# Spreading an attention stage's side jobs: projections every fourth step, softplus behind a later projection

## The chip, the cores and the metric

One core of one Trainium2 chip runs the whole kernel. The metric is device time in microseconds, the median of several executions. TensorE multiplies matrices, VectorE and GpSimd work elementwise, ScalarE evaluates functions such as the exponential, and SP issues DMA transfers. Each engine runs its own list of instructions in order and waits on semaphores that the others raise.

## What is computed

Four sequences of 1024 tokens, 256 wide, go through attention with 16 heads of 16, a residual sum and a layer norm, and then a mixture of 8 experts (each token goes to 2 of them, up to a capacity of 640 slots, the hidden layer is 1024 wide), a second residual sum and a second layer norm. The attention is particular in its queries and keys:

```python
q_mag = jax.nn.softplus(q)
k_mag = jax.nn.softplus(k)
q_embed = jnp.stack([q_mag * jnp.cos(qp), q_mag * jnp.sin(qp)], axis=-1).reshape(B_, H, S_, 2 * D)
k_embed = jnp.stack([k_mag * jnp.cos(kp), k_mag * jnp.sin(kp)], axis=-1).reshape(B_, H, S_, 2 * D)
scores = jnp.einsum('bhsd,bhtd->bhst', q_embed, k_embed) / D ** 0.5
attn = jax.nn.softmax(scores, axis=-1)
out = jnp.einsum('bhst,bhtd->bhsd', attn, v)
```

## The kernel before

It has two blocks one after the other, `attention` and `experts`. The change is all in the first.

**Steps.** Attention runs over 16 groups, each of 4 heads of one sequence (4 groups to a sequence), and a group is 16 steps: two halves of 512 queries times 8 tiles of 128 keys. So there are 256 steps, numbered through. In a step TensorE does 12 matmuls of scores (`scores`, L683: each of 4 heads in three terms, since the fp32 operands are split in a high and a low part) into two of three PSUM buffers `spsum`; ScalarE turns each buffer into probabilities with one exponential of 128 x 1024 (L520); and TensorE multiplies the probabilities of the step before with the values (`values`, L707) into `opsum`. Scores of a step may start when the buffer three halves back has been exponentiated. Every 8 steps VectorE copies `opsum` away (`read_outputs`, L939), and TensorE's first values of the next 8 steps wait for that copy. `sums` then takes reciprocals of the softmax sums in two parts, 2 and 6 steps later, and GpSimd normalises behind the second part.

**Jobs.** All other work of TensorE is cut into jobs, put by hand at steps by `misc_schedule` (negative steps come before attention). A job's matmuls stand between a step's scores and its values, and write one shared PSUM bank, `misc`; a job may start when VectorE has read out the job before it (`begin`, `read_out`).

- `qk`: one unit, a quarter of the queries and keys of two groups (a pair of groups, c): 4 fp32 matmuls of 512 columns. VectorE copies the result to `raw` and -|raw| to `soft`; ScalarE makes an Exp and a Ln of it (`softplus`, L488 and L489) one step later; VectorE and GpSimd multiply with the angles and split the result (`split_unit`, `split_rest`) two steps later, and it is stored to DRAM. SP loads it as `stacks` one group ahead (`fill`).
- `norms`, `count`: a bound on the scores. GpSimd squares the unit (L410), a 128 x 128 bf16 matmul sums over each head, VectorE takes the largest (L822), and a flag per pair tells whether the group needs a slower form with row maxima (it doesn't with these inputs). All of TensorE, VectorE and SP read the flag before a group.
- `v`: values of the next sequence. `project`: the output projection of the sequence just finished, whose operand `aT` SP gathers from the normalised outputs (`gather_heads`, L356); VectorE adds it to `res`, the residual, which SP has loaded (L380), and takes the statistics of the layer norm.
- `turn`, `router`, `place`: transposes, the router, and the places of the tokens in the expert slots. Behind `place`, GpSimd writes the tokens out with two indirect DMAs per tile (`scatter`, L430). `TAIL` holds these steps counted from the end of the sequence.

**The queue of SP in the last group.** SP's list is fixed: gather of block 29, then a wait until all scatters of the third sequence have landed, then the load of `res` for the fourth, then the gather of block 30. The first projection of the fourth sequence stands at step 255 and needs the gathers up to block 30.

After step 255 come the rest of the fourth sequence in two halves, a barrier, and `experts`.

## Time and profile before

| | us |
|---|---|
| runs, median of 3 (lowest, highest) | 1163.32 (1161.23, 1166.64) |
| the profiled execution's own time | 1165.94 |
| its span, first to last instruction | 1164.1 |
| TensorE busy with matmuls | 964.4 |
| VectorE busy | 689.8 |
| ScalarE busy | 647.6 |
| GpSimd busy | 435.5 |

The mean granted clock of TensorE over the span is 0.907 of full speed. Attention's steps run from 53.5 us to about 754; before them lies the prologue, and behind them, to about 824, the tail of the fourth sequence. "PE" in a profile is TensorE, "PEld" its weight loads, "ACT" ScalarE, "DVE" VectorE and "POOL" GpSimd.

### The profile page before, as it was taken

The numbers are of one execution on the slowest core, as the hardware profiler recorded it, in microseconds if no ns is written. First come the engines' busy times: TensorE is split into PE (matmuls) and PEld (weight loads), VectorE is DVE, ScalarE is ACT, GpSimd is POOL, SyncE is SP. The second block draws the span as 40 slices with busy tenths as digits, with TensorE's granted clock in tenths as the row PEclk, the third lists the DMA queues.
The fourth block names the chain that finished last, engine by engine and source line by source line (L and its number), as shares of the span: only waits on it lengthen the run. The fifth ranks groups of instructions, "written<-read, shape, count | busy, mean of one in ns | idle before, by whom it ended". The sixth has DMA issues, their size and how long they took to land. (4 is left out here: it accounts for less than half of the span.)

```text
span 1164.1 us, 19340 instructions
## 1 busy us (share of the span) xinstructions
PE 964.4 (83%) x7589; PEld 543.4 (47%) x7589; DVE 689.8 (59%) x1119; ACT 647.6 (56%) x750; POOL 435.5 (37%) x294
## 2 busy tenths in 40 slices
PE   4499999999998998998999988941588898889870
PEld 2233333433433433433434422331488898889870
DVE  5846375477585377586268551374367656775536
ACT  1177977767787776776776777800213331333224
POOL 1454062152077053068044042035144544445321
PEclk8799999999999999999999998955688988899885
DMA  5476343042363342343333232101534343342228
GB/s 195 162 232 218 119 150 130 31 152 76 119 218 117 113 150 78 119 163 135 122 106 122 78 127 92 46 23 35 171 97 109 67 94 92 106 109 27 23 36 277
DMA packets 67094, 134.94 MB, mean 116 GB/s; under 512 B 8467, under 2 KB 40148, under 8 KB 66224
## 3 DMA queue, kind: packets, MB, share of 16 engines
q1 hardware_dynamic: 47520, 84.55, 21.7%
q0 software_dynamic: 19472, 49.04, 14.6%
q8 instruction: 62, 1.02, 0.4%
q14 instruction: 40, 0.33, 0.1%
HBM read 71.95 MB, written 61.95 MB: 115 GB/s over the span
## 5 line engine op out<-in xcount | busy, mean ns | idle before, releaser
L520 ACT ACTIVATE prob<-spsum 128x1024 f32<-128x1024 f32 x512 | 492.6, 1021 | 172.1 <-PE spsum L683 157.5
L707 PE MATMUL opsum<-prob,val 128*17 128x512 f32 x2048 | 274.9, 609 | 10.6 <-DVE oraw L939 10.2
L683 PE MATMUL spsum<-area_q 32*128 32x512 f32 x1536 | 142.0, 436 | 19.0 <-ACT prob L520 9.6
L683 PE MATMUL spsum<-stacks 32*128 32x512 f32 x1536 | 137.0, 433 | 5.9 <-ACT prob L520 5.3
L683 PEld LDWEIGHTS spsum<-area_q 32*128 32x128 f32 x1536 | 73.3, 187 | 141.1 <-ACT prob L520 78.2
L441 POOL TENSOR_TENSOR onorm<-oraw,oden 128x512 f32<-128x512 f32 x32 | 42.1, 1316 | 252.9 <-DVE oden L946 252.5
L683 PEld LDWEIGHTS spsum<-stacks 32*128 32x128 f32 x1536 | 73.5, 186 | 124.2 <-ACT prob L520 77.1
L410 POOL TENSOR_TENSOR square<-raw 128x512 bf16<-128x512 f32 x32 | 60.3, 1883 | 173.4 <-DVE raw L793 173.2
L946 DVE RECIPROCAL oden<-oden 128x256 f32<-128x256 f32 x64 | 112.2, 1753 | 2.2
L1121 POOL DMA_INDIRECT sum_scratch<-eo,add_idx x40 | 62.1, 1553 | 132.4 <-ACT eo L1210 132.4
L1201 ACT ACTIVATE hraw<-hp,b 128x640 f32<-128x640 f32 x64 | 50.9, 795 | 84.5 <-DVE hid L1283 46.4
L1177 PE MATMUL yp<-area_q,hid 128*128 128x256 f32 x480 | 76.6, 317 | 15.4 <-DVE hid L1283 15.4
L1210 ACT ACTIVATE eo<-biased,gate 128x256 f32<-128x256 f32 x40 | 20.4, 510 | 123.6 <-DVE biased L1296 123.6
L430 POOL DMA_INDIRECT dispatched<-res,scatter_idx x64 | 67.4, 1054 | 51.7 <-DVE scatter_idx L929 34.0
L1283 DVE TENSOR_TENSOR hid<-hraw,hid 128x640 fp32r<-128x640 f32 x64 | 82.5, 1290 | 2.2
L707 PEld LDWEIGHTS opsum<-prob,val 128*17 128x17 f32 x2048 | 34.4, 95 | 104.8 <-ACT prob L520 64.8
L1177 PE MATMUL yp<-w2s,hid 128*128 128x256 f32 x480 | 72.3, 309 | 12.5 <-DVE hid L1283 12.5
L412 POOL TENSOR_TENSOR area_s<-emb,area_s 128x1024 fp32r<-128x1024 f32 x32 | 75.6, 2362 | 16.9 <-DVE area_s L804 16.9
L1177 PEld LDWEIGHTS yp<-area_q,hid 128*128 128x128 f32 x480 | 68.5, 218 | 20.1 <-DVE hid L1283 20.1
L1281 DVE CAST hid<-hraw 128x640 fp32r<-128x640 f32 x64 | 58.7, 918 | 31.7 <-ACT hraw L1201 13.0
L1177 PEld LDWEIGHTS yp<-w2s,hid 128*128 128x128 f32 x480 | 65.8, 211 | 16.4 <-DVE hid L1283 16.3
L939 DVE COPY oraw<-opsum 128x512 f32<-128x512 f32 x32 | 22.1, 691 | 82.5 <-PE opsum L707 76.9
(168 smaller groups left out, 1198.4 us busy)
## 6 DMA issues: line engine op xcount, KB each, us to landing
split_scratch<-area_s POOLq DMA_DIRECT2D x56, 512.0 KB
stacks<-split_scratch SPq DMA_DIRECT2D x32, 512.0 KB
area_k<-in_w SPq DMA_DIRECT2D x16, 1024.0 KB, 7.5
area_q<-split_scratch SPq DMA_DIRECT2D x28, 512.0 KB, 5.3
dispatched<-blank POOLq DMA_DIRECT2D x1, 5300.0 KB, 23.6
rows<-dispatched SPq DMA_DIRECT2D x8, 662.5 KB, 4.2
xT<-in_xT SPq DMA_DIRECT2D x4, 1024.0 KB, 8.6
res<-in_x SPq DMA_DIRECT2D x4, 1024.0 KB, 8.3
```

Of the source, the lines that this page charges most:

```text
L410: pool.tensor_tensor(square[:], raw[:], raw[:], ALU.mult).then_inc(s_square, 1)
L412: pool.tensor_tensor(split[u % 2][:, 1], emb[:], split[u % 2][:, 0].bitcast(F32), ALU.subtract).then_inc(s_split, 1)
L430: pool.indirect_dma_start(disp_d, bass.IndirectOffsetOnAxis(ap=scatter_idx[:, k, t:t + 1], axis=0), res[:, t, :], None, bounds_check=SLOTS ...
L520: act.activation(prob[u % NPB][:], spsum[u % NSB][:].rearrange("p a n -> p (a n)"), ACT.Exp, scale=HD ** -0.5).then_inc(s_exp, 1)
L683: ins = pe.matmul(spsum[u % NSB][:, j % 2, :], kst[par][rows, a, P * kt:P * (kt + 1)], qst[par][rows, b, cols], start=i == 0, stop=i == 2 ...
L707: ins = pe.matmul(opsum[32 * j:32 * j + HD + 1, :], val[b % 2][:, kt, h0 + j, :], prob[(2 * s + j // 2) % NPB][:, HALF * (j % 2):HALF * (j ...
L946: tell(dve.reciprocal(half, half), s_sums)
L1121: pool.indirect_dma_start(sum_d, bass.IndirectOffsetOnAxis(ap=add_idx[e % 2][:, t:t + 1], axis=0), eo[e % 2][:, t, :], None, bounds_check= ...
L1177: ins = pe.matmul(yp[n % 2][:, 0:DIM], hids[:, a, m, P * t:P * (t + 1)], w2s[e % 2][:, b, m, :], start=m == 0 and i == 0, stop=m == HK - 1 ...
L1201: act.activation(hraw[n % NH][:].rearrange("p (h n) -> p h n", h=2), hp[n % 2][:, :, 0:CH], ACT.Gelu, bias=b1[:, e, m:m + 1]).then_inc(s_g ...
L1281: dve.tensor_copy(hids[:, 0, m], hraw[n % NH][:]).then_inc(s_hhi, 1)
L1283: dve.tensor_tensor(hids[:, 1, m], hraw[n % NH][:], hids[:, 0, m].bitcast(F32), ALU.subtract).then_inc(s_hid, 1)
```

## The change

Each sequence's qk, v and output projections are spread over the steps, one big job every fourth step with the qk jobs at every eighth. A unit's softplus moves from the step after its qk job to a later step that holds a big job, and its split to the step behind that (`softplus_steps`). `raw`, `soft` and `aT` become two buffers each, `square` four. The four norms jobs of a pair become one, with four matmuls of 32 columns into four strips of the bank, one row per head, and the flag is worked out from one row after a transpose. The second part of `sums` comes a step earlier. `TAIL` of the first three sequences is later: the norm at steps 30 and 31 instead of 18 and 19, the first turn at 32 instead of 22, the place at 52 instead of 36, and the scatter takes a tile every step instead of every other. SP loads the next `xT` in the first group of a sequence instead of the second.

```diff
@@ def misc_schedule
     for i in range(4):
         put(-14 + 3 * i, ("qk", 0, i))
-        put(-10 + 3 * i, ("norms", 0, i))
         put(-13 + 3 * i, ("v", 0, i))
+        put((1, 5, 9, 13)[i], ("qk", 1, i))
+    put(-1, ("norms", 0))
     put(-1, ("count", 0))
-    for grp in range(0, NG - 2, 2):
-        c, s0 = grp // 2 + 1, STEPS * grp
+    put(17, ("norms", 1))
+    put(19, ("count", 1))
+    for b in range(BATCH - 1):
+        s0 = STEPS * GROUPS * b
         for i in range(4):
-            put(s0 + (1, 5, 9, 13)[i], ("qk", c, i))
-            put(s0 + (6, 10, 14, 18)[i], ("norms", c, i))
-        put(s0 + 19, ("count", c))
-        if grp % GROUPS == 2:
-            for i in range(4):
-                put(s0 + STEPS + (4, 7, 12, 15)[i], ("v", grp // GROUPS + 1, i))
+            put(s0 + (22, 30, 38, 46)[i], ("qk", 2 * b + 2, i))
+            put(s0 + (34, 42, 50, 58)[i], ("v", b + 1, i))
+            put(s0 + (54, 62, 70, 78)[i], ("qk", 2 * b + 3, i))
+        for c, s in ((2 * b + 2, s0 + 53), (2 * b + 3, s0 + 85)):
+            put(s, ("norms", c))
+            put(s + 2, ("count", c))
...
+def softplus_steps(at):
+
+    big = sorted(s for s in at if any(job[0] in ("qk", "v", "project") for job in at[s]))
+    steps = {}
+    for s in at:
+        for job in at[s]:
+            if job[0] == "qk":
+                later = [h for h in big if s + 2 <= h <= s + TB]
+                steps[4 * job[1] + job[2]] = later[0] if later and s >= 0 else s + 1
+    return steps
...
-TAIL = [dict(project=(11, 12, 15, 16), rstd=17, norm=18, norm2=19, turn=(22, 24, 26, 27),
-             router=(23, 25, 28, 29), exp=30, top=31, place=36)] * (BATCH - 1) + [
+TAIL = [dict(project=(10, 18, 26, 28), rstd=29, norm=30, norm2=31, turn=(32, 35, 39, 43),
+             router=(33, 36, 40, 44), exp=45, top=46, place=52)] * (BATCH - 1) + [
...
+        def softplus_at(s):
+            return [u for u in sorted(soft_at) if soft_at[u] == s]
+
+        def splits_at(s):
+            return softplus_at(s - 1)
@@ def sums_at
-            s -= (2, 6)[part]
+            s -= (2, 5)[part]
@@ def gather_heads
-                if b and blk % (2 * GROUPS) == 0:
+                if b >= 2 and blk % (2 * GROUPS) == 0:
-                    sp.wait_ge(s_full, number["project", b - 1, 3] + 1)
+                    sp.wait_ge(s_full, number["project", b - 2, 3] + 1)
@@ SP, by group
-                if grp % GROUPS == 1 and b < BATCH - 1:
+                if grp % GROUPS == 0 and b < BATCH - 1:
@@ GpSimd
-                    if b < BATCH - 1 and t % 2 == 0 and t0 <= t // 2 < t1:
-                        scatter(u, (t // 2,))
+                    if b < BATCH - 1 and t0 <= t < t1:
+                        scatter(u, (t,))
@@ ScalarE
-                for job in jobs_at(s - 1):
-                    if job[0] == "qk":
-                        softplus(4 * job[1] + job[2])
+                for u in softplus_at(s):
+                    softplus(u)
@@ TensorE, run
-                    pe.wait_ge(s_square, 4 * c + i + 1)
-                    ins = pe.matmul(misc[:], blocks[:], square[:], start=True, stop=True)
+                    pe.wait_ge(s_square, 4 * c + 4)
+                    for j in range(4):
+                        ins = pe.matmul(misc[32 * j:32 * (j + 1), :], blocks[:, 0:P:4], square[:, j],
+                                        start=True, stop=True)
                 elif kind == "count":
-                    pe.wait_ge(s_over, c + 1)
-                    ins = pe.matmul(misc[0:1, 0:1], over[:], ones_col[:], start=True, stop=True)
+                    pe.wait_ge(s_top, c + 1)
+                    ins = pe.matmul(misc[0:1, 0:P], tops[:], ident[:], start=True, stop=True)
@@ VectorE, read_out
-                    if u := 4 * c + i:
-                        dve.wait_ge(s_square, u)
+                    u = 4 * c + i
+                    raw, soft = raws[u % 2], softs[u % 2]
+                    if u >= 2:
+                        dve.wait_ge(s_square, u - 1)
...
+                    tell(dve.tensor_reduce(tops[:], misc[:], AX.X, ALU.max), s_top)
+                    tell(dve.memset(pairs[:], 0.0), s_free)
                 elif kind == "count":
...
+                    tell(dve.tensor_copy(pairs[:], misc[0:1, 0:P]), s_free)
+                    top, row = pairs[:, 0:P // 2], pairs[:, P // 2:]
+                    link(dve.tensor_tensor(top, top, row, ALU.max))
+                    link(dve.tensor_tensor(row[:, 0:P // 4], top[:, 0:P // 4], top[:, P // 4:], ALU.mult))
+                    link(dve.tensor_reduce(row[:, P // 4:P // 4 + 1], row[:, 0:P // 4], AX.X, ALU.max))
+                    tell(dve.tensor_scalar(flags[0:1, c:c + 1], row[:, P // 4:P // 4 + 1],
+                                           BOUND ** 2 * HD, None, ALU.is_gt), s_flag)
```

## Rows read from the trace of the kernel before

**Rows 1.** Chain of waits, its first piece (start us, us, what).

```profile
823.23 0.06 issue
```

**Rows 2.** Stretches: attention's 255 steps, group 14, group 15.

```profile
53.52:746.94 693.42, 649.82 (x5609) 254.44 (x5609) 399.57 (x587) 520.67 (x574) 256.28 (x196) 0.98 0.37 128
...
670.73:717.18 46.45, 38.04 (x333) 12.93 (x330) 14.70 (x32) 30.87 (x33) 18.30 (x18) 0.85 0.43 136
717.18:746.94 29.76, 29.76 (x304) 10.90 (x300) 9.89 (x10) 28.66 (x30) 2.57 (x2) 1.00 0.16 46
```

**Rows 3.** Timeline of TensorE around a v job (start us, us, engine, line).

```profile
196.04 0.97 PE L683 MATMUL spsum<-stacks 32*128 32x512 f32 x12
196.94 2.00 PE L562 MATMUL misc<-wqkv,xT 128*128 128x256 f32 x8
...
203.83 0.97 PE L683 MATMUL spsum<-stacks 32*128 32x512 f32 x12
```

**Rows 4.** Timeline of TensorE: a qk job, a norms job, the next qk step.

```profile
147.84 0.98 PE L683 MATMUL spsum<-area_q 32*128 32x512 f32 x12
...
152.55 0.39 PE L568 MATMUL misc<-square,blocks 128*128 128x512 bf16 x1
...
158.64 0.97 PE L683 MATMUL spsum<-area_q 32*128 32x512 f32 x12
```

**Rows 5.** Timeline of ScalarE in the same steps ([idle before <-releaser]).

```profile
152.65 1.94 ACT L520 ACTIVATE prob<-spsum 128x1024 f32<-128x1024 f32 x2 [1.87 <-PE spsum L683]
154.48 0.63 ACT L488 ACTIVATE soft<-soft 128x512 f32<-128x512 f32 x1
...
155.68 3.79 ACT L520 ACTIVATE prob<-spsum 128x1024 f32<-128x1024 f32 x4
```

**Rows 6.** Timeline of TensorE: two turn and two router steps begin and end.

```profile
296.63 0.97 PE L683 MATMUL spsum<-stacks 32*128 32x512 f32 x12
...
307.32 0.97 PE L683 MATMUL spsum<-stacks 32*128 32x512 f32 x12
```

**Rows 7.** Waits of ScalarE, 60 to 745 us (total us, times, longest).

```profile
ACT prob L520 <- remote: 12.0, 4, 4.8
```

**Rows 8.** Timeline of TensorE at the edge of groups 0 and 1.

```profile
104.38 1.33 PE L707 MATMUL opsum<-prob,val 128*17 128x512 f32 x8 [1.94 <-DVE oraw L939]
105.64 1.65 PE L683 MATMUL spsum<-stacks 32*128 32x512 f32 x12
...
107.77 1.36 PE L707 MATMUL opsum<-prob,val 128*17 128x512 f32 x8
```

**Rows 9.** Groups of instructions: GpSimd's squares (busy us, mean ns).

```profile
L410 POOL TENSOR_TENSOR square<-raw 128x512 bf16<-128x512 f32 x32 | 60.3, 1883 | 173.4 <-DVE raw L793 173.2
```

**Rows 10.** Timeline of VectorE: the second half of a normalisation.

```profile
283.51 1.76 DVE L881 TENSOR_SCALAR res<-res,mv,lnt 128x256 f32<-128x256 f32 x4
```

**Rows 11.** Timeline: TensorE's step 228; first and last scatter of GpSimd.

```profile
679.54 0.97 PE L683 MATMUL spsum<-area_q 32*128 32x512 f32 x12
...
684.26 1.04 POOL L430 DMA_INDIRECT dispatched<-res,scatter_idx  x1 [13.65 <-DVE scatter_idx L929]
...
705.94 0.97 POOL L430 DMA_INDIRECT dispatched<-res,scatter_idx  x1 [0.30 <-issue]
```

**Rows 12.** Groups by form: VectorE's norm readouts in the prologue.

```profile
L822 DVE TENSOR_REDUCE tops<-spsum 128x1 f32<-128x512 f32 x4 | 2.8, 692 | 0.4 <-PE spsum L568 0.3
```

**Rows 13.** Timeline of SP in group 15.

```profile
729.78 0.61 SPq L380 DMA_DIRECT2D res<-in_x  x1
741.65 23.45 SPq L356 DMA_DIRECT2D aT<-onorm  x8
```

**Rows 14.** DMA issues: the load of res (KB each, us to landing).

```profile
res<-in_x SPq DMA_DIRECT2D x4, 1024.0 KB, 8.3
```

**Rows 15.** Timeline of VectorE in the tail: the last copy of outputs.

```profile
754.01 0.69 DVE L939 COPY oraw<-opsum 128x512 f32<-128x512 f32 x1 [1.87 <-PE opsum L707]
```

**Rows 16.** Timeline of GpSimd: one scatter beside a split.

```profile
525.13 2.02 POOL L430 DMA_INDIRECT dispatched<-res,scatter_idx  x1 [0.30 <-issue]
```

More of the change, by code:

```diff
@@ L92, in build @@
     jobs = misc_schedule()
+    soft_at = softplus_steps(jobs)
     first, last = min(jobs), NSTEP + TAIL[-1]["place"] + 1
@@ L112, in build @@
         areas = (area_k, area_q, area_s)
-        attention(nc, jobs, number, first, last, x_d, xT_d, wq_d, wk_d, wv_d, wo_d, bias_d, wr_d,
+        attention(nc, jobs, soft_at, number, first, last, x_d, xT_d, wq_d, wk_d, wv_d, wo_d, bias_d, wr_d,
                   br_d, trig_d, ident_d, tri_d, blocks_d, rev_d, base_d, blank_d, number_d, w1_d,
@@ L126, in weight_views, with attention @@
     return raw1, raw2, w1s, w2s
-def attention(nc, jobs, number, first, last, x_d, xT_d, wq_d, wk_d, wv_d, wo_d, bias_d, wr_d, br_d,
+def attention(nc, jobs, soft_at, number, first, last, x_d, xT_d, wq_d, wk_d, wv_d, wo_d, bias_d, wr_d, br_d,
               trig_d, ident_d, tri_d, blocks_d, rev_d, base_d, blank_d, number_d, w1_d, w2_d,
@@ L150, in attention @@
         blocks = sb("blocks", [P, P], BF16)
-        square = sb("square", [P, HALF], BF16)
-        ones_col = sb("ones_col", [P, 1])
+        square = sb("square", [P, 4, HALF], BF16)
         rev = sb("rev", [P, TB, EXPERTS])
@@ L159, in attention @@
         xT = sb("xT", [P, KC, SEQ])[:]
-        raw = sb("raw", [P, HALF])
-        soft = sb("soft", [P, HALF])
+        raws = [sb(f"raw{i}", [P, HALF]) for i in range(2)]
+        softs = [sb(f"soft{i}", [P, HALF]) for i in range(2)]
         emb = sb("emb", [P, 2, HALF])
@@ L164, in attention @@
                  for i in range(2)]
-        tops = sb("tops", [P, 4])
-        top2 = sb("top2", [P, 3])
-        over = sb("over", [P, 1])
+        tops = sb("tops", [P, 1])
+        pairs = sb("pairs", [1, P])
         flags = sb("flags", [1, NG // 2], I32)
@@ L180, in attention @@
         onorm = sb("onorm", [P, HALF])
-        aT = sb("aT", [P, KC, SEQ])
+        aTs = [sb(f"aT{i}", [P, KC, SEQ]) for i in range(2)]
         res = sb("res", [P, TB, WIDE])
@@ L216, in attention @@
         s_store = [sem(f"s_store{i}") for i in range(4)]
[L217 removed]
+        s_square, s_top, s_flag = sem("s_square"), sem("s_top"), sem("s_flag")
         s_fill = [sem(f"s_fill{i}") for i in range(2)]
@@ L405, in split_rest @@
                 u = 4 * c + i
+                raw = raws[u % 2]
                 pool.wait_ge(s_raw, u + 1)
-                if u:
-                    pool.wait_ge(s_full, number["norms", (u - 1) // 4, (u - 1) % 4] + 1)
-                pool.tensor_tensor(square[:], raw[:], raw[:], ALU.mult).then_inc(s_square, 1)
+                if c:
+                    pool.wait_ge(s_full, number["norms", c - 1] + 1)
+                pool.tensor_tensor(square[:, i], raw[:], raw[:], ALU.mult).then_inc(s_square, 1)
                 pool.wait_ge(s_hi, u + 1)
@@ L449, in _ @@
             for s in range(first, last + 1):
-                for job in jobs_at(s - 2):
-                    if job[0] == "qk":
-                        split_rest(*job[1:])
+                for u in splits_at(s):
+                    split_rest(u // 4, u % 4)
                 if s == 4:
@@ L485, in softplus @@
             def softplus(u):
+                soft = softs[u % 2]
                 act.wait_ge(s_abs, u + 1)
@@ L811, in read_out @@
                 if kind == "qk":
-                    if u := 4 * c + i:
-                        dve.wait_ge(s_square, u)
+                    u = 4 * c + i
+                    raw, soft = raws[u % 2], softs[u % 2]
+                    if u >= 2:
+                        dve.wait_ge(s_square, u - 1)
                     tell(dve.tensor_copy(raw[:], misc[:]), s_free)
@@ L971, in _ @@
                     read_out(job)
-                for job in jobs_at(s - 2):
-                    if job[0] == "qk":
-                        split_unit(*job[1:])
+                for u in splits_at(s):
+                    split_unit(u // 4, u % 4)
                 if s == first + 3:
```

19 lines of the change are left out of this document (2 added, 17 removed).

## The prediction

> **What bounds the kernel now.** I read the chain of waits first: its first piece starts at 823.2 us [rows 1], so it shows the experts' stage alone, behind a barrier, and says nothing of the attention stage that the change edits. A microsecond taken from attention, or from the tail between its last step and the barrier, is still a microsecond of the whole, because the experts start only when that tail is through.
>
> So I cut attention into stretches [rows 2]. Its first 255 steps take 693.42 us, and TensorE is busy for 649.82 of them, ScalarE for 520.67. Group 15 has no jobs of its own: its first 15 steps take 29.76 us, or 1.984 us a step, with TensorE never idle and ScalarE nearly full. Two engines are level there. 255 x 1.984 = 505.9, so 187.5 us of attention are extra.
>
> Where do they come from? A job too big for the free slots shows its price in the steps around it. A value projection: from 196.04 to 203.83, one step with the job and two without take 7.79 us, 1.84 above three plain ones, nearly all of the job's 2.00 us of matmuls [rows 3]. A query or key projection: the four steps from 147.84 to 158.64 take 10.80 us, 2.86 above plain [rows 4]. Both jobs are the same size on TensorE, so about 1.0 us is something else. ScalarE tells what [rows 5]: it sits idle 1.87 us while TensorE projects, then, a step later, spends 1.2 us on the softplus (154.48 to 155.68) and TensorE waits in its turn. The two engines lose time one after the other, not together. 28 x 2.86 + 24 x 1.84 = 124.2. Turn and router jobs: four steps with two of each, 296.63 to 307.32, are 10.69 us, so 1.38 per pair, 12 x 1.38 = 16.5 [rows 6]. Group 14 takes 46.45, 14.7 above plain [rows 2], with no big job in it; ScalarE is held there four times by something that the profile cannot name, 12.0 us in all [rows 7]. I call that the unnamed stall, 13.6 us, and give the other 1.1 to the place job. What is left, 187.5 - 124.2 - 16.5 - 14.7 = 32, are waits at group edges such as the one at 104.38: VectorE is late with the copy of the outputs, TensorE stands 1.94 us, and the next scores take 1.65 instead of 0.97 us because the clock has fallen [rows 8].
>
> **The change, part by part.** *Softplus behind a later projection.* ScalarE's 1.87 us hole [rows 5] takes the 1.2 us softplus with 0.6 to spare; its input was made four or more steps before. A qk job should then cost what a v job costs. I take 1.80 for all 52 big jobs (28 qk, 12 v, 12 output projections), between 1.7 (some slack of the plain step is used up too) and the 2.00 us of matmuls: 93.6. If the cover fails, each costs 1.06 again. Unit 7 alone keeps an uncovered softplus: 1.0. The first two steps stay 2.8 above.
>
> *One norm job per pair.* 28 matmuls with readouts go, 7 jobs of four 32-column matmuls come. The old one is a matmul of 0.39 us, 0.32 of it not overlapped. The new one is not in the trace; the values matmuls, which also write four 32-row strips, are eight of 512 columns in 1.36 us even at the fallen clock [rows 8], so strips overlap. Bounds: 0.3 if all four run together, 1.6 (4 x 0.39) one after another. I take 0.5, near the first: 7 x 0.5 = 3.5 (2 to 11).
>
> *Second raw and soft buffers, sums a step earlier, 8-step spacing.* They take VectorE's late splits off the group edges. One edge keeps its old spacing, that of step 17, where unit 7's split still precedes the copy: 1.94 of standing and 1.3 of fallen clock (0.28 and 0.31 in two rounds of values, 0.68 in scores), 3.2 [rows 8].
>
> *New waits.* (a) The norm job at steps 85, 149 and 213 stands three steps behind the projection that covers the last softplus. There VectorE must first take that projection's sum and statistics and the reciprocal; then comes the split, and GpSimd's 1.88 us square [rows 9]. I get the square 1.6 us late; bounds 0 and 2.9. 3 x 1.6 = 4.8. (b) The turn now follows the second half of the normalisation by one step instead of three. VectorE has two halves to do, 1.76 us each [rows 10], plus 1.0 of small operations, and at steps 94 and 158 it first reads a qk job. I get TensorE waiting 3.1 us at steps 96 and 160 and 1.0 at 224; with 1.3 each for a fallen clock as in [rows 8], 9.8 (bounds 1 and 15). (c) The scatter takes a tile every step, not every other. Sixteen indirect DMAs and two normalisations hold GpSimd from 684.26 to 706.91, 22.65 us [rows 11]; eight steps with two big jobs last about 20. The split at step 123 and the normalisation at 125 come late, and VectorE's copy at 128 waits on them: 3 us, twice, 6 (0 to 10). Place and router odds and ends: 3.
>
> Sum of attention: 505.9 + 93.6 + 16.5 + 3.8 + 3.5 + 3.2 + 4.8 + 9.8 + 6 + 3 = 650.1. The unnamed stall I keep: 663.7, so 29.7 less than before.
>
> *Prologue.* Three of four readouts of 0.69 us [rows 12] leave VectorE, the engine that is late there: -2.1 (0 to -4).
>
> *Tail.* Here the change costs. The last of the interleaved scatters moves from step 228 to 244. The first indirect DMA starts 4.7 us after its step (679.54 to 684.26) and the last ends 22.65 later [rows 11]. Let X be the start of step 255, 746.94 before. Step 244 is X - 22.1, so GpSimd ends at X + 5.3; with 2 us to land (an estimate, from 0 to 8) X + 7.3. On SP's queue the load of res waits for that, and the gather of block 30 stands behind it. Before, they were issued at 729.78 and 741.65, X - 17.2 and X - 5.3 [rows 13]. The projection at step 255 needs that gather, and VectorE's readout needs res, which lands 8.3 us after issue [rows 14]: X + 16. A second projection and the last values follow, at half clock after so long an idle, and the copy that the tail hangs on, 754.01 or X + 7.1 before [rows 15], comes at X + 22: +15 (9 to 18).
>
> Sum: -29.7 - 2.1 + 15 = -16.8. The profiled execution took 1165.94 us (span 1164.1); 1149.1 on that footing, and as the median of the runs, 1163.32, lies 2.6 lower, **1147 us** (1146.5).
>
> **The rivals.** *The unnamed stall goes.* It lies where sixteen scatters back to back meet the loads of stacks and of the expert weights; the scatter leaves that place. Against: the loads stay, and at steps 117 to 125 scatter and a load of stacks meet anew. 1147 - 13.6 = 1133.
>
> *More waits, no slower.* If (a) to (c) reach their upper bounds, 8.7 + 15 + 10 for 20.6, the norm matmuls run one by one (+7.5) and the tail costs 18: 1147 + 13 + 7.5 + 3 = 1170 with all; half of that, 1159, is the likelier form.
>
> *The softplus is not hidden.* ScalarE in order could hold the next exponentials. Against it the 0.6 us of spare. 28 x 1.06 = 30 more: 1177.
>
> *Slower: the denser scatter drags.* One mechanism: GpSimd's indirect DMAs stretch when VectorE works beside them, and now they sit on the way of a group edge (twice) and of the tail. The row at 525.13 shows it: 2.02 instead of 0.97 us, with VectorE in a split [rows 16]. If all sixteen did, 16 x 1.04 = 16.6 us on each of three places: 1147 + 50 = 1197. It decides from 0.34 us per DMA. Against it: in [rows 11] they ran at 0.97 to 1.04 with VectorE at light work, and at steps 244 to 255 it is light again.
> The Trainium skill, "SBUF — State Buffer", section "SBUF: two separate sides", says that a VectorE operation holding the port pair it shares with GpSimd keeps GpSimd from writing the descriptors of its own DMAs. The row at 525.13 agrees (2.02 us); by that rule the two middle scatters would stretch where they meet a split, and the last would not.
>
> **How the numbers follow.** The forecast 0.42 (own range 1139 to 1156); the stall gone 0.27 (1126 to 1139); more waits 0.13 (1154 to 1166); slower 0.11; softplus not hidden 0.07. The range 1128 to 1164 leaves out most of the last two and the edge of the second. A run of this kernel tells 0.5%, some 6 us, from no change. Faster, below 1157.5: 0.42 + 0.27 + 0.04 = 0.73. Slower, above 1169: 0.11 + 0.07 - 0.02 = 0.16. Same 0.11.
>
> **What would show it.** Right: softplus rows starting 1.9 us after the exponentials of a step with a big job, and no ScalarE idle over 1 us behind it; steps 38 to 62 with two big jobs in eight at 19.5 us; TensorE waiting for VectorE's normalised res at 96 and 160; the res load issued after 255's scores and VectorE's last copy some 20 us after X. Wrong: four-step groups still near 10.8, TensorE waits on the norm job at every pair, or a tail copy within 10 us of X. The forecast fails most easily on the unnamed stall, and on the three waits, which no row of before shows at their new places.

## The result, and the profile after

The change makes the kernel slower: 1199.88 us (1191.89 to 1206.43, 10 runs) against 1162.83 us (1158.32 to 1166.64, 10 runs), a ratio of 1.0316 (95% interval 1.0286 to 1.0345). The forecast was 1147 us, range 1128 to 1164, so it missed by 53 us, and on the wrong side. The profiled execution took 1204.11 us (span 1202.3).

Stretches of the changed kernel: us, then busy time and instructions of PE, PEld, DVE, ACT and POOL, granted clock, DMA share, GB/s. In order: the first 255 steps, groups 7, 11 and 15, group 4.

```profile
52.09:790.77 738.68, 661.67 (x5610) 266.03 (x5611) 396.54 (x567) 523.57 (x574) 255.65 (x196) 0.93 0.35 120
364.76:426.51 61.75, 45.05 (x365) 17.77 (x361) 29.56 (x54) 33.23 (x37) 28.83 (x25) 0.83 0.33 114
562.62:623.38 60.76, 46.71 (x363) 18.36 (x360) 29.88 (x54) 33.10 (x37) 28.99 (x25) 0.83 0.31 104
744.87:790.77 45.90, 37.25 (x310) 12.58 (x311) 12.38 (x22) 28.08 (x30) 18.32 (x18) 0.81 0.32 99
229.02:266.56 37.54, 37.42 (x340) 14.43 (x336) 21.60 (x26) 33.14 (x37) 13.11 (x10) 1.00 0.34 119
```

The 255 steps take 45.3 us more than before [rows 2]; the prologue and all that follows step 255 together give 7 back. What was to get shorter did: group 4, 47.81 us before, takes 37.54, with TensorE never idle. The time is lost in a few groups, 7, 11 and 15 above all, where TensorE stands and its granted clock falls to 0.81 to 0.83.

Waits of TensorE, 53 to 790 us, and of ScalarE, 110 to 790 us (total, times, longest):

```profile
PE spsum L705 <- ACT prob L541: 23.3, 7, 10.6
PE spsum L705 <- issue: 13.7, 3, 8.0
PE misc L589 <- POOL square L431: 10.8, 5, 4.9
PE misc L609 <- DVE res L900: 8.6, 3, 3.5
PE misc L616 <- DVE x1T L869: 6.0, 3, 2.0
PE misc L573 <- DVE pairs L846: 5.6, 2, 2.8
```

```profile
ACT prob L541 <- remote: 36.7, 7, 11.0
```

The last row is the unnamed stall of [rows 7], now 36.7 us where it was 12.0. Its longest piece, at step 120 (start us, us, engine line op, [idle before <-releaser]):

```profile
391.74 1.04 PE L705 MATMUL spsum<-stacks 32*128 32x512 f32 x12
...
392.73 1.05 PE L729 MATMUL opsum<-prob,val 128*17 128x512 f32 x8
...
393.17 0.99 POOL L451 DMA_INDIRECT dispatched<-res,scatter_idx  x1 [0.30 <-issue]
...
402.12 0.97 POOL L451 DMA_INDIRECT dispatched<-res,scatter_idx  x1 [0.30 <-issue]
403.40 0.97 POOL L451 DMA_INDIRECT dispatched<-res,scatter_idx  x1 [0.31 <-issue]
403.71 1.02 ACT L541 ACTIVATE prob<-spsum 128x1024 f32<-128x1024 f32 x1 [11.03 <-remote]
404.79 1.65 PE L705 MATMUL spsum<-stacks 32*128 32x512 f32 x10 [10.58 <-ACT prob L541]
...
406.65 0.69 DVE L958 COPY oraw<-opsum 128x512 f32<-128x512 f32 x1 [13.80 <-remote]
```

By the record the scores are done at 392.78, the exponential that waits only for them starts 10.9 us later, and all that time GpSimd issues one indirect DMA every 1.28 us. "Remote" means that an engine waited for a semaphore that came long after the recorded end of the instruction that raises it; below, such an exponential is called late. ScalarE is not alone in this: VectorE's copy at 406.65 waits for the values of 392.73, which end at 393.78, and starts 12.9 us later. So the delay is not ScalarE's own. The same happens in group 11 and, at steps 249 to 253, in group 15. There the DMA queues are nearly idle, at 46 GB/s (DMA of 757 to 785 us):

```profile
DMA packets 1385, 1.29 MB, mean 46 GB/s; under 512 B 501, under 2 KB 1143, under 8 KB 1383
```

So neither heavy traffic nor loads of stacks are needed for it.

The Trainium skill, "Perfetto Trace Analysis", section "Tensor Engine Instruction (MATMUL, LD_WEIGHTS)", says that the end reported for a matmul is computed and that its semaphore goes out when PSUM has acknowledged the write. By that, these rows leave open whether the matmuls or only their semaphores were late; no run here shows which.

Three more places, one each. GpSimd's blanks (it clears the expert slots, 5.3 MB), and TensorE at step 4:

```profile
49.97 2.23 POOL L416 DMA_DIRECT2D dispatched<-blank  x1
...
61.23 3.67 SPq L349 DMA_DIRECT2D stacks<-split_scratch  x4
...
73.73 1.65 PE L705 MATMUL spsum<-area_q 32*128 32x512 f32 x12 [8.02 <-issue]
```

In the kernel before:

```profile
74.29 2.20 POOL L396 DMA_DIRECT2D dispatched<-blank  x1
```

Step 4 needs the second half of group 0's stacks. With the blanks 24 us earlier, its load is issued while they are under way (they land 30.4 us after issue, by the profile's list of DMAs), and step 3 takes 10.17 us in place of 2.10.

The turn at step 96 and the router at 97:

```profile
310.73 3.56 DVE L900 TENSOR_SCALAR res<-res,mv,lnt 128x256 f32<-128x256 f32 x8
314.44 1.09 PE L609 MATMUL misc<-ident,res 128*128 128x128 f32 x4 [3.46 <-DVE res L900]
315.46 1.91 PE L729 MATMUL opsum<-prob,val 128*17 128x512 f32 x8
317.49 0.69 DVE L958 COPY oraw<-opsum 128x512 f32<-128x512 f32 x1 [3.20 <-PE opsum L729]
319.46 0.69 DVE L869 COPY x1T<-misc 128x512 f32<-128x512 f32 x1 [1.28 <-issue]
320.30 1.48 PE L616 MATMUL misc<-wr,x1T 128*128 128x8 f32 x8 [2.03 <-DVE x1T L869]
```

The wait for the normalised rows, 3.46 us, is the one that was forecast. But step 96 opens a group: VectorE must copy the finished outputs first, which waits for TensorE's values behind that same turn, then read the group's flag (1.28 us of "issue"), and only then read the turn out, for which the router waits. Steps 96 to 98 take 19.4 us.

Placing at 116, the norm job at 117, a projection at 118:

```profile
380.44 1.89 DVE L935 TENSOR_TENSOR before<-before,rs 128x8 bf16<-128x8 bf16 x1
...
384.14 0.69 DVE L845 TENSOR_REDUCE tops<-misc 128x1 f32<-128x512 f32 x1
384.91 0.17 DVE L846 MEMSET pairs<- 1x128 f32 x1
...
385.13 3.41 PE L573 MATMUL misc<-xT,wqkv 128*128 128x512 f32 x4 [2.81 <-DVE pairs L846]
```

The single bank comes free only when VectorE has worked out the slots and read the norms, and the projection then takes 3.41 us, 1.98 at step 126, at a granted clock of 0.57.

The softplus, in group 3, and SP and VectorE in the tail:

```profile
152.69 3.95 ACT L541 ACTIVATE prob<-spsum 128x1024 f32<-128x1024 f32 x4 [0.16 <-PE spsum L705]
156.53 0.63 ACT L509 ACTIVATE soft<-soft 128x512 f32<-128x512 f32 x1
157.19 0.63 ACT L510 ACTIVATE soft<-soft 128x512 f32<-128x512 f32 x1
158.57 7.83 ACT L541 ACTIVATE prob<-spsum 128x1024 f32<-128x1024 f32 x8 [0.75 <-PE spsum L705]
```

```profile
781.50 0.61 SPq L400 DMA_DIRECT2D res<-in_x  x1
...
797.87 0.69 DVE L958 COPY oraw<-opsum 128x512 f32<-128x512 f32 x1 [1.87 <-PE opsum L729]
```

Softplus fits in the hole of [rows 5], which is 0.75 us afterwards where it was 1.87. The last copy comes 7.1 us after step 255 starts (790.77), just as in [rows 15]: up to that copy the tail lost nothing.

### The profile page after: what moved, and what is told of

Its sections match the earlier page's. It is cut to its first block and busy times, and to the rows that moved or that the text cites. A ratio compares the mean times of both kernels' runs of the same rounds, so it can differ in the third digit from the quotient of the medians.

```text
span 1202.3 us, 19259 instructions
## 1 busy us (share of the span) xinstructions
PE 967.9 (81%) x7589; PEld 548.5 (46%) x7589; DVE 683.4 (57%) x1094; ACT 650.5 (54%) x750; POOL 436.4 (36%) x294
## 5 line engine op out<-in xcount | busy, mean ns | idle before, releaser
L729 PE MATMUL opsum<-prob,val 128*17 128x512 f32 x2048 | 282.7, 622 | 7.0 <-DVE oraw L958 5.0
L431 POOL TENSOR_TENSOR square<-raw 128x512 bf16<-128x512 f32 x32 | 65.6, 2049 | 333.6 <-DVE raw L815 333.6
L705 PE MATMUL spsum<-stacks 32*128 32x512 f32 x1536 | 142.5, 442 | 28.3 <-ACT prob L541 22.6
L705 PE MATMUL spsum<-area_q 32*128 32x512 f32 x1536 | 137.7, 438 | 11.6 <-issue 10.7
L705 PEld LDWEIGHTS spsum<-stacks 32*128 32x128 f32 x1536 | 77.0, 190 | 150.5 <-ACT prob L541 75.8
L705 PEld LDWEIGHTS spsum<-area_q 32*128 32x128 f32 x1536 | 75.9, 190 | 129.9 <-issue 78.9
L729 PEld LDWEIGHTS opsum<-prob,val 128*17 128x17 f32 x2048 | 36.7, 96 | 107.4 <-ACT prob L541 56.6
L451 POOL DMA_INDIRECT dispatched<-res,scatter_idx x64 | 63.3, 988 | 53.9 <-DVE scatter_idx L948 35.9
L1195 PE MATMUL yp<-area_q,hid 128*128 128x256 f32 x480 | 71.7, 305 | 12.9 <-DVE hid L1301 12.9
L1195 PE MATMUL yp<-w2s,hid 128*128 128x256 f32 x480 | 70.7, 304 | 12.8 <-DVE hid L1301 12.8
L573 PE MATMUL misc<-xT,wqkv 128*128 128x512 f32 x120 | 65.7, 674 | 13.4 <-DMA wqkv<-in_wk 7.8
L1195 PEld LDWEIGHTS yp<-area_q,hid 128*128 128x128 f32 x480 | 64.6, 207 | 16.6 <-DVE hid L1301 16.6
L1195 PEld LDWEIGHTS yp<-w2s,hid 128*128 128x128 f32 x480 | 64.2, 206 | 16.7 <-DVE hid L1301 16.6
## 6 DMA issues: line engine op xcount, KB each, us to landing
dispatched<-blank POOLq DMA_DIRECT2D x1, 5300.0 KB, 30.4
```

Of the source, the lines that this page charges most:

```text
L431: pool.tensor_tensor(square[:, i], raw[:], raw[:], ALU.mult).then_inc(s_square, 1)
L451: pool.indirect_dma_start(disp_d, bass.IndirectOffsetOnAxis(ap=scatter_idx[:, k, t:t + 1], axis=0), res[:, t, :], None, bounds_check=SLOTS ...
L573: ins = pe.matmul(misc[:], wqkv[:, qk, k, P * ct:P * (ct + 1)], xT[:, k, HALF * half:HALF * (half + 1)], start=k == 0, stop=k == KC - 1)
L705: ins = pe.matmul(spsum[u % NSB][:, j % 2, :], kst[par][rows, a, P * kt:P * (kt + 1)], qst[par][rows, b, cols], start=i == 0, stop=i == 2 ...
L729: ins = pe.matmul(opsum[32 * j:32 * j + HD + 1, :], val[b % 2][:, kt, h0 + j, :], prob[(2 * s + j // 2) % NPB][:, HALF * (j % 2):HALF * (j ...
L1195: ins = pe.matmul(yp[n % 2][:, 0:DIM], hids[:, a, m, P * t:P * (t + 1)], w2s[e % 2][:, b, m, :], start=m == 0 and i == 0, stop=m == HK - 1 ...
```

## The experiments

Theory one, **burst**: TensorE's signals come late while GpSimd issues indirect DMAs back to back. Theory two, **ran ahead**: GpSimd keeps no step of its own. It is held to a step only by the waits in its list, and the change has moved those (the splits) from every fourth step to every eighth, and later. The rivals stand with each run. Each ratio is against the kernel before, on the same chip; step and group times are from one profiled execution each.

**1. Scatter paced** (changed kernel).

```
+ pace = 2 if b < BATCH - 2 else 1
- if b < BATCH - 1 and t0 <= t < t1:
-     scatter(u, (t,))
+ if b < BATCH - 1 and t % pace == 0 and t0 <= t // pace < t1:
+     if pace == 2:
+         pool.wait_ge(s_pv, s - 1)
+     scatter(u, (t // pace,))
```

> The changed kernel (1199.9 us), but the scatters of blocks 0 and 1 run one tile every second step, and GpSimd waits ahead of each tile until TensorE has finished the values of two steps earlier. Block 2's scatter stays back to back. Theory 'burst' (TensorE's semaphores reach ScalarE late while GpSimd issues indirect DMAs one behind the other): the late exps at steps 120 to 122 and 184 to 186 go, 15.3 and 14.3 us, and those of group 15 stay: 1170 us (1166 to 1176). Rival 'place' (these steps stall since placing, one norm job and a load of stacks meet there): nothing of it depends on the pace of the scatter: 1194 to 1203 us, with the late exps still in groups 7 and 11.

Measured: 1183.78 us, 1.0164 (1.0129 to 1.0199), so 16 us of the expected 30. Steps 120 to 122 fall from 23.0 to 8.4 us and 184 to 186 from 22.1 to 8.0, as "burst" says, and group 15, left alone, keeps its stall. But GpSimd, held up by a split, issues the last eight DMAs in a row again, and groups 8 and 12 take 4.3 and 4.0 us more. ScalarE's waits, 100 to 790 us, of which 13 us are group 15's:

```profile
ACT prob L544 <- remote: 18.5, 5, 8.1
```

**2. Dense scatter in the kernel before.**

```
- if b < BATCH - 1 and t % 2 == 0 and t0 <= t // 2 < t1:
-     scatter(u, (t // 2,))
+ if b < BATCH - 1 and t0 <= t < t1:
+     scatter(u, (t,))
```

> The kernel before (1162.8 us) with one line of the change: the scatter of one tile at every step in place of every second. GpSimd's steps are still held by a unit's split every fourth step, so a run is some 8 indirect DMAs long in place of 4. Theory 'burst': groups 6 and 10, which had no exp late by more than 0.8 us, get some, 3 to 10 us each; group 14's 13.6 us stay as they are, since its scatter was back to back already: 1169 to 1183 us. Rival 'place': 1160 to 1166 us.

Measured: 1174.39 us, 1.0084 (1.0056 to 1.0111): in the expected range, for another reason than expected. ScalarE's "remote" waits grow by 1.8 us only (13.8 for 12.0): one exponential in group 6 is late and none in group 10, though GpSimd now issues up to eight indirect DMAs in a row there. So eight in a row need not make one late. The larger loss, 9.1 and 8.6 us in these two groups, is GpSimd's list: a unit's square stands behind eight DMAs, VectorE's next readout behind the square, and TensorE's norm job and values behind that readout.

```profile
354.51 0.69 DVE L815 COPY raw<-misc 128x512 f32<-128x512 f32 x1 [7.72 <-POOL square L410]
355.79 1.91 PE L707 MATMUL opsum<-prob,val 128*17 128x512 f32 x8 [5.83 <-DVE raw L815]
```

**3. Blanks later, alone.**

```
- if s == 4:
+ if s == 7:
      clear_slots()
```

> The changed kernel with the clearing of the slots moved from GpSimd's step 4 to its step 7, behind the split of unit 4 where it stood before. Theory 'ran ahead' (GpSimd keeps no step of its own; without the splits of units 4 and 5 ahead of it, the 5.3 MB of blanks left at 50.0 us in place of 74.3 and delayed the second half of group 0's stacks): step 3 falls from 10.2 us to 2.1, steps 4 and 5 by 1 to 2 us together: 1190 us (1187 to 1193). Rival: the stacks are late for another reason (their store, the new place of the splits): 1197 to 1203 us, step 3 still at 10 us.

Measured: 1198.53 us, 1.0276 (1.0222 to 1.0331). Step 3 is back at 2.1 us, as expected, but the time is not: step 17 grows from 9.0 to 15.4 us. The buffer for unit 7's split waits for the store of unit 5, which stands behind the blanks as it did before the change. But the blanks now leave 4.8 us later than before the change (79.08) while step 17 starts 4.1 us earlier, and the wait grows from 1.3 us to 8.1:

```profile
101.70 1.27 POOL L431 TENSOR_TENSOR square<-raw 128x512 bf16<-128x512 f32 x1
...
109.37 0.69 DVE L826 CAST area_s<-emb 128x1024 fp32r<-128x1024 f32 x1 [8.09 <-DMA split_scratch<-area_s]
110.10 0.69 DVE L958 COPY oraw<-opsum 128x512 f32<-128x512 f32 x1
110.94 1.91 PE L729 MATMUL opsum<-prob,val 128*17 128x512 f32 x8 [7.20 <-DVE oraw L958]
```

**4. Norms two steps earlier, placing at 49.**

```
- dict(project=(10, 18, 26, 28), rstd=29, norm=30, norm2=31, turn=(32, 35, 39, 43),
-      router=(33, 36, 40, 44), exp=45, top=46, place=52)
+ dict(project=(10, 12, 18, 26), rstd=27, norm=28, norm2=29, turn=(32, 35, 39, 43),
+      router=(33, 36, 40, 44), exp=45, top=46, place=49)
```

> The changed kernel with the last two projections two steps earlier or more (steps 10, 12, 18, 26), rstd and norm at 27 to 29, the turns left at 32, 35, 39, 43, and placing at 49, so that it no longer stands one step ahead of the norm job and two ahead of a projection. Theory 'vector late' (the turn at step 32 waits for VectorE's eight row normalisations, which stand behind a readout; the projection at 54 waits for the bank that VectorE frees only behind the placing): steps 96 to 98 and 160 to 162 fall from 19.4 us to about 9.5, 224 to 226 from 12.5 to 8.5, 118 and 182 from 8.3 to 4: 1168 us (1162 to 1176), the late exps of the scatter still there, some steps earlier. Rival: VectorE has no room there either and the wait moves with the jobs: 1190 to 1200 us.

Measured: 1181.85 us, 1.0127 (1.0086 to 1.0168). The placing part held: steps 117 and 118 go from 11.3 to 9.3 us, 181 and 182 to 7.7, and the moved scatter stalls less there (groups 7 and 11 take 11.9 and 10.2 us less, placing included). The turn part missed: 96 to 98 still take 19.0 us, 160 to 162 20.8. What both kernels share is a turn on a group's first step.

**5. Four repairs together** (blanks at GpSimd's step 18; projections, norms, turns and placing respaced; norm job 1 later; scatter every second step).

```
- put(17, ("norms", 1)); put(19, ("count", 1))
+ put(24, ("norms", 1)); put(26, ("count", 1))
+ dict(project=(10, 12, 16, 18), rstd=19, norm=23, norm2=24, turn=(28, 32, 36, 40),
+      router=(29, 33, 37, 41), exp=43, top=44, place=47)
+ dict(..., turn=(27, 29, 31, 33), router=(28, 30, 32, 34), exp=35, top=36, place=38)  # block 2
+ go = t - 2
+ if b < BATCH - 1 and go % 2 == 0 and t0 <= go // 2 < t1:
+     pool.wait_ge(s_pv, s - 1)
+     scatter(u, (go // 2,))
```

> The changed kernel with all four repairs together: blanks at GpSimd's step 18; norm job 1 and its count at 24 and 26; projections of a block's output at 10, 12, 16, 18, rows normalised at 23 and 24, turns from 28, placing at 47 (block 2: turns 27 to 33, placing at 38); scatter from two steps behind the placing, one tile every second step, held by TensorE's values. If the ledger of the changed kernel's trace is right (45 us of late exps behind back-to-back scatters, 10 us at steps 3 to 5, 7 us at steps 17 and 18, 24 us of turns that wait, 9 us at steps 118 and 182), these 95 us go and little new comes: 1105 us (1100 to 1122). Rival: the single misc bank and VectorE are so full that each wait returns elsewhere, as step 17 did when the blanks were moved alone: 1130 to 1155 us.

Measured: 1156.78 us, 0.9927 (0.9901 to 0.9953), a little under half of the gain hoped for. Step 17 stays at 9.0 us with the norm job gone from it: it was the splits of units 6 and 7, one step apart, ahead of the copy. And the second turn now stands at step 32, the boundary, again.

**6. The same with the blanks at step 4.**

> The repaired kernel of the run before, with the blanks alone back at GpSimd's step 4, where the change has them. With the norm job of pair 1 at step 24 there is slack behind step 17, so the price of the early blanks should show whole this time: step 3 at 10 us, 8 to 10 us more than the repaired kernel. Rival: it is taken up by later waits as in the run where they were moved alone: 0 to 3 us more.

Measured: 1164.66 us, 0.9994 (0.9976 to 1.0011): 7.9 us more, step 3 at 9.1 us. Early blanks cost 8 us where no later wait takes it up.

**7. Plain DMAs in place of the indirect ones.** It leaves out the dispatch of blocks 0 to 2.

```
+ n = P * (2 * t + k)
+ pool.dma_start(dump_d[n:n + P], res[:, t, :]).then_inc(s_scat, 16)
- pool.indirect_dma_start(disp_d, ..., res[:, t, :], ...).then_inc(s_scat, 16)
```

> The changed kernel, but the scatters of blocks 0 to 2 are plain DMAs of the same rows from GpSimd's queue to fixed rows of a scratch tensor, so the experts get no rows of these blocks; number, size and pace of the DMAs stay. Theory 'indirect' (it is the indirect form, for which GpSimd reads the indices and writes the descriptors itself, that makes TensorE's semaphores late): the late exps of groups 7, 11 and 15 go, 45 us: 1155 us (1150 to 1162). Rival 'any DMA of GpSimd' (any run of DMAs issued by GpSimd back to back does it): 1192 to 1205 us with the late exps in place.

Measured: 1168.46 us, 1.0031 (1.0014 to 1.0049). The late exponentials are gone: steps 120 to 122, 184 to 186 and 249 to 253 take 7.8, 7.8 and 10.0 us, 45.1 less together. The stretch from step 255 to the end is 9.1 us longer, so the whole shows less; 7.1 of that is the last copy of outputs, 14.2 us after step 255 starts for 7.1. These DMAs left faster than the indirect ones, twelve in 6.45 us:

```profile
387.32 6.45 POOL L455 DMA_DIRECT2D dump<-res  x12
```

So it is not GpSimd's queue nor the pace of DMAs as such. The edit changes two things at once, the form and where the rows go (one block of a scratch tensor, not single rows of the slots); no run parts the two.

**8. Softplus early again** (changed kernel).

```
- steps[...] = later[0] if later and s >= 0 else s + 1
+ steps[...] = s + 1
```

> The changed kernel with each unit's softplus one step behind its own projection, as before, and so the split too; all else as changed. Theory 'hidden' (softplus between the exps of a plain step costs ScalarE's 1.26 us nearly whole, behind a later projection's exps nothing): about 1 us for each of 28 units, less the 5 us by which unit 7's earlier split relieves the norm job at step 17 and the 10 us of steps 3 to 5, since the split of unit 4 then stands ahead of the blanks again: 1212 us (1205 to 1222). Rival: ScalarE's gap behind its own projection would have covered it as well: 1180 to 1190 us, only the reliefs show.

Measured: 1182.84 us, 1.0156 (1.0132 to 1.0181), 17 us faster than the changed kernel: the rival's number. Both effects are there. In groups without stalls (2, 3, 4, 8, 12) the early softplus costs 0.8 to 1.9 us for two units. But with it the splits come earlier: steps 3 to 5 take 8.9 us for 17.9, 117 and 118 5.9 for 11.3, the norm job at 85, 149 and 213 does not wait (2.1 for 4.0), and 120 to 122 and 184 to 186 take 15 for 22 to 23.

**9. First turn off the boundary** (changed kernel).

```
- turn=(32, 35, 39, 43), router=(33, 36, 40, 44)
+ turn=(33, 36, 39, 43), router=(35, 37, 40, 44)
```

> The changed kernel with only the first turn of a block moved from step 32 to 33, its router from 33 to 35, and the second turn from 35 to 36, its router from 36 to 37; the norms stay where they are. Theory 'boundary' (step 32 of a block begins a group of steps: VectorE reads the turn out only behind the copy of the finished outputs, which waits for TensorE's values behind that same turn, and behind the group's flag, and the router waits one step later for that readout; that is why moving the norms two steps earlier left the stall in place): steps 96 to 98 and 160 to 162 fall from 19.4 us to 10 to 12, 224 to 226 from 12.5 to 9: 1177 us (1172 to 1183). Rival 'norm' (VectorE has the normalised rows so late that the turn waits at any of these steps): 1192 to 1203 us, the idle time moved to steps 97 to 100.

Measured: 1184.08 us, 1.0160 (1.0136 to 1.0185). Steps 96 to 98 take 11.7 us, 160 to 162 10.2, 224 to 226 6.4: 23 us less, as "boundary" has it. The time shows 16 of them; groups 5, 11 and 13 each take about 1.5 us more.

**10. Repaired kernel, second version** (no turn at a boundary, two steps to most routers, placing at 49, unit 7's softplus five steps on).

```
+ dict(project=(10, 12, 16, 18), rstd=19, norm=20, norm2=22, turn=(25, 28, 33, 39),
+      router=(27, 29, 35, 41), exp=43, top=44, place=49)
+ dict(..., turn=(25, 28, 30, 33), router=(27, 29, 31, 35), exp=36, top=37, place=41)  # block 2
+ steps[...] = later[0] if later and s >= 0 else s + (1 if s < 0 else 5)
```

> The repaired kernel of 1156.8 us with three things more: no turn at a group boundary nor one step behind a split, and two steps from most turns to their router (turns 25, 28, 33, 39, routers 27, 29, 35, 41; block 2 25, 28, 30, 33 and 27, 29, 31, 35), placing at 49 (block 2: 41), and unit 7's softplus five steps behind its projection so that units 6 and 7 are not split one step apart. If 'boundary' holds and the stall of steps 17 and 18 was the two splits in a row: 7 us there, 6 us at steps 97 and 98 and 4 at 101 and 102, twice each, 5 us at 111 and 112, twice: 1120 us (1112 to 1132). Rival: each wait returns elsewhere: 1145 to 1160 us.

Measured: 1146.82 us, 0.9848 (0.9823 to 0.9872), in the rival's range: part of the gain returned as other waits. Steps 17 and 18 take 4.6 us for 12.4, 96 to 98 8.4. New: step 31 takes 10.1 us, since unit 7's store now stands behind the blanks, and the projections at 86 and 150 wait for the bank behind the earlier norms.

**11. The same with the softplus early.**

> The kernel of the run before with each softplus one step behind its own projection again, all else alike. In the groups of the changed kernel without stalls the later softplus was worth 0.7 to 0.9 us a unit against the run with the early one (groups 2, 3, 4, 8, 12: 1.4 to 1.9 us for two units). Theory 'hidden': 28 units by 0.8: 22 us more than the run before (15 to 30). Rival 'splits' (what counts is where the splits fall on VectorE and GpSimd, and they fall here two steps or more from the turns either way): within 8 us of the run before.

Measured: 1160.46 us, 0.9959 (0.9945 to 0.9973): 13.6 us more, half a microsecond a unit, between the two forecasts. It is no clean price: step 31 gives back 8.2 us (1.9 for 10.1), since unit 7's store leaves ahead of the blanks again, and without that gain the early softplus costs 0.8 us a unit. That in turn holds other places where the splits fall, as steps 120 to 122 and 184 to 186, 3.9 and 4.0 us longer.

**12. Wait for landed scatters** (changed kernel).

```
  if b < BATCH - 1 and t0 <= t < t1:
+     if t:
+         pool.wait_ge(s_scat, 16 * 2 * (TB * u + t))
      scatter(u, (t,))
```

> The changed kernel with one wait more: ahead of each tile of blocks 0 to 2 GpSimd waits until all scatters issued so far have landed, so that no more than two indirect DMAs are ever under way; still one tile at every step, nothing else held. Theory 'under way' (TensorE's semaphores are late once several indirect DMAs stand unfinished): the late exps of groups 7, 11 and 15 shrink from 45 us to 10 or less: 1162 us (1155 to 1170). Rival 'issue' (it is the number issued in a stretch of time, and two land quickly enough that the pace hardly falls): 30 us or more of late exps stay: 1185 to 1203 us.

Measured: 1229.21 us, 1.0547 (1.0519 to 1.0575). The late exponentials are gone as "under way" has it: no "remote" wait of ScalarE is left, groups 7 and 11 take 46.7 and 46.5 us. But the time lies outside both forecasts. GpSimd now stands in its waits with a normalisation behind them, and steps 129 and 193 take 22.1 and 23.5 us:

```profile
431.78 1.28 POOL L462 TENSOR_TENSOR onorm<-oraw,oden 128x512 f32<-128x512 f32 x1
433.19 0.69 DVE L960 COPY oraw<-opsum 128x512 f32<-128x512 f32 x1 [22.85 <-POOL onorm L462]
...
434.03 1.91 PE L731 MATMUL opsum<-prob,val 128*17 128x512 f32 x8 [19.34 <-DVE oraw L960]
```

The first 255 steps take 741.3 us, about as in the changed kernel, and the rest takes 24.7 us more. That is the tail of the prediction: the last scatter ends 14.0 us after step 255 starts (793.23), the load of `res` waits for it, and the last copy of outputs comes 30.0 us after that start:

```profile
823.25 0.69 DVE L960 COPY oraw<-opsum 128x512 f32<-128x512 f32 x1 [1.87 <-PE opsum L731]
```

The run does not part few DMAs under way from few issued in a stretch of time: a pair leaves every 4.6 us here (412.26 and 416.84), in place of every 2.56.

**13. Third version: run 10 with blanks at step 33, norms later, unit 7's softplus four steps on, and the wait of run 12.**

```
+ norm=23, norm2=24, turn=(28, 33, 36, 40), router=(29, 35, 39, 41)
...
+ if go: pool.wait_ge(s_scat, 16 * 2 * (TB * u + go // 2))
```

> The kernel of 1146.8 us with its last long stalls taken out: blanks at GpSimd's step 33, behind the stores of units 7 and 8 (step 31 waited 8.2 us for stacks whose store stood behind the blanks), unit 7's softplus four steps behind its projection, the rows normalised at 23 and 24 again (the projections at steps 86 and 150 waited 3.6 and 2 us for the bank that VectorE freed behind the norms at 20), turns 28, 33, 36, 40 (block 2: 27, 29, 31, 33), and each tile of the scatter waits until the tile before has landed. Sum of these: 8 + 6 + 3 of step 217, 5 to 10 of the late exps at steps 122 to 132 and 186 to 197: 1126 us (1118 to 1138). Rival: the waits return elsewhere, as in the two runs before this: 1140 to 1150 us.

Measured: 1148.25 us, 0.9856 (0.9816 to 0.9897), no gain: what steps 31, 86 and 150 gave, steps 129 and 193 (8.7 and 9.2 us) and the last copy of outputs (13.5 us after step 255 starts) took, as in run 12.

**14. Run 13 with one indirect DMA a step and no wait for landing.**

```
- if b < BATCH - 1 and go % 2 == 0 and t0 <= go // 2 < t1:
-     if go: pool.wait_ge(s_scat, 16 * 2 * (TB * u + go // 2))
-     scatter(u, (go // 2,))
+ if b < BATCH - 1 and 2 * t0 <= go < 2 * t1:
+     scatter(u, (go // 2,), (go % 2,))
```

> The kernel of 1148.3 us without its wait for landed tiles, and with its scatter one indirect DMA at every step (held by TensorE's values of two steps before) in place of two at every second. In the run that waited for landings a pair took 4.6 us from one issue to the next free one, about two plain steps, so one a step should leave one or two under way. Theory 'under way': late exps of the three scatters together under 6 us; the waits for landing at steps 129, 193 and 255 go (6.6, 7.2 and 6.4 us): 1130 us (1122 to 1138). Rival 'issue in pairs or alone is alike': late exps as in the kernel of 1146.8 us, 9 to 12 us in groups 7, 8, 11 and 12: 1138 to 1146 us.

Measured: 1139.74 us, 0.9786 (0.9761 to 0.9812), the fastest of all. Its first 255 steps, and ScalarE's waits in 100 to 790 us:

```profile
51.28:720.85 669.57, 639.06 (x5610) 258.16 (x5611) 387.64 (x566) 522.91 (x574) 257.97 (x196) 0.98 0.38 131
```

```profile
ACT prob L545 <- remote: 10.0, 4, 3.2
```

In group 15 no exponential is late any more; in blocks 0 and 1 GpSimd still catches up behind a split (runs of six). One DMA a step in the list is therefore not one a step in time, and the rival on that point held.

## Why the prediction was wrong

The forecast had 663.7 us for the first 255 steps; they took 738.7, 75.0 more. Set against the forecast's own prices for the same steps:

| place (steps) | forecast | measured | more |
|---|---|---|---|
| late exponentials (120-122, 184-186, 249-253) | 25.4 + 13.6 kept | 70.7 | 31.6 |
| turn (96-98, 160-162, 224-226) | 35.4 | 51.3 | 15.9 |
| stacks behind the blanks (3-5) | 7.8 | 17.9 | 10.2 |
| placing, norms, projection (117-118, 181-182) | 12.5 | 22.7 | 10.1 |
| splits of units 6 and 7 (17-18) | 7.7 | 11.8 | 4.1 |

These are 71.9 of the 75.0. From step 255 on it took 5.7 us less than before where 15 more were forecast, and so gave 20.7 of it back; the prologue gave 1.4 for 2.1. 75.0 - 20.7 + 0.7 = 55.0, which is 1204.1 against 1149.1 on the profiled footing.

**The unnamed stall: the step that failed most.** "The unnamed stall I keep": one, 13.6 us. There were three, 45.2 us. The prediction put it "where sixteen scatters back to back meet the loads". The first half of that was the cause: run 7 takes the indirect DMAs away and the stall with them, run 1 takes the density away, and group 15 has it at 46 GB/s. [Rows 11] showed the run of sixteen, 684.26 to 705.94, around the 12.0 us of [rows 7]; in blocks 0 and 1 of the kernel before, splits kept the scatter in runs of two and four, and none of the four waits of [rows 7] lies there (all are at steps 233 to 235). The change spaces the splits eight steps apart and takes a tile at every step, and in all three scatters fourteen or more of the sixteen now leave one behind the other, with at most a normalisation between. The rival "the stall goes" had the sign wrong.

**New waits (b), the turn.** The wait for VectorE's rows was there, 3.5 us at its longest for 3.1. What was missed is that step 96 opens a group, so that copy and flag stand ahead of the turn's readout; run 9 shows it.

**Left out: what is not in the diff's lines.** Nothing was costed for the blanks, which the diff doesn't touch: it moves a wait that stood ahead of them. Nor for the placing one step ahead of a norm job. Of the splits of units 6 and 7 only the old edge, 3.2 us, was kept; run 10, which sets them five steps apart, takes 4.6 us for steps 17 and 18.

**The tail.** +15 was forecast because step 244's scatter was timed against steps that run at 2 us. The late exponentials stretched steps 244 to 254 to 37.9 us for the forecast's 22.1, while GpSimd went on: its last indirect DMA before step 255 was issued at 779.2, 11.6 us ahead of step 255, not 5 behind it, and the last copy came at X + 7.1 as before. So the one miss hid the other, by luck and not by the forecast. Where the stall is gone the term comes in part, X + 14.2 in run 7 and X + 11.6 in run 14, and in run 12 the chain is as drawn: 16.0 us from the end of the last scatter to the last copy, 16.7 forecast. The 2 us for a DMA to land, for which the forecast had no row, are 2.3 in run 12 (GpSimd's waits). The other 5.7 us lie behind the last scatter of the tail, whose last DMA is issued 67.8 and 67.9 us after X in the two kernels, and so in a stretch that the change doesn't touch; no run shows their cause.

**What held.** The softplus hides (the hole and the 0.75 us left), at 19.7 us for steps 38 to 45 against 19.5, but it is worth less than the 1.06 us a unit that was taken: 0.4 to 0.95 in groups without stalls (run 8), 0.5 over the whole of run 11. In the changed kernel its later splits cost more than it gives: run 8 without it is 17 us faster. (a): the norm job at 85, 149 and 213 makes steps of 4.0 us, 4.1 forecast.

**New waits (c).** 3 us each were forecast, about 0.5 came: steps 123 to 130 take 18.2 us for 17.7 of plain steps and one big job. The hold is there, VectorE's copy at step 128 waits 4.0 us for GpSimd's normalisation, but the late exponentials had already stretched the steps ahead of it, so this too was at least in part luck. Where none is late, in run 12 with its added waits, the same copy holds step 129 for 22.1 us.

**The rival "denser scatter drags"** had the culprit and the side, not the mechanism: it needed DMAs stretched by 0.34 us each.

```profile
L451 POOL DMA_INDIRECT dispatched<-res,scatter_idx x64 | 63.3, 988 | 53.9 <-DVE scatter_idx L948 35.9
```

Mean 988 ns: they were not stretched. The rule of the Trainium skill, "SBUF — State Buffer", section "SBUF: two separate sides", by which a split would stretch the scatters it meets, had little to work on here; the largest indirect DMA of the changed kernel took 1.26 us.

**Open.** By what TensorE's signals are held, and how many indirect DMAs in a row it takes: runs of six make an exponential 3.2 to 3.7 us late in run 10, a run of eight makes none late in run 2. Pairs that wait for the pair before are enough to be rid of it (run 12), plain DMAs to consecutive rows don't cause it (run 7); one a step in GpSimd's list is not enough behind a split (run 14).

## What to carry to other kernels

An engine with a list of its own is held to the others' pace only by the waits in that list, so a change that moves or thins out waits also moves everything between them: list what else that engine issues, and ask how far it can now run ahead. A stall that no row names should not be carried over as a constant: ask first which of its neighbours the change multiplies. And a job's place has a price by what stands on the reading engine's list there (a group's copy and flag, a split one step before), which an even spacing on TensorE doesn't see.

## What the runs showed of the hardware

While GpSimd issued ten to twelve indirect DMAs back to back, 1.28 us apart, what waited for TensorE started up to 10.9 us (ScalarE) and 12.9 us (VectorE) after the recorded end of the matmuls, at 46 GB/s of DMA traffic as well as beside a load of stacks; the DMAs themselves kept their 0.97 us. Plain DMAs from the same queue, issued more than twice as densely (0.54 us apart) to consecutive rows, did nothing of the kind.
